# A fused attention and FFN block: y of the last segment placed and its sums spread by TensorE, with a new order of all engines

## Chip, cores and metric

The kernel runs on the 8 cores of one Trainium2 chip. Each core computes two of the sixteen sequences, alone. The metric is the device time of the slowest core in microseconds (us).

## The reference, cut to what matters

Each sequence x has 1024 tokens of 256 channels. The block is an attention with 16 heads of 16 channels and then an FFN of width 704 whose operands are rounded blockwise to FP4:

```
h = layernorm(x) * (1 + ca) + sa
att = softmax(causal(q k^T / 4));  y = att v          # 16 heads
x = x + ga * (y @ w_proj + b_proj)
h = layernorm(x) * (1 + cb) + sb
x = x + gb * (fp4(silu(fp4(h) wg^T) * (fp4(h) wu^T)) wd^T)
```

## The kernel before, in words

**Order.** The work is cut into stages. For every engine a string in ORDER gives the order of its stages by hand, one letter a stage. Nothing is chosen at run time; an engine waits at a stage for the semaphores of that stage, and all behind it waits too. Stages are named here as in the code, without the batch where it is batch 1, the last: proj(3) is the projection of the last pair of token tiles, up(6,0) the first half of "up" of tile 6.

**Attention.** The queries are cut into five segments; the last two have 256 tokens each, and segment 4 is tokens 768 to 1023 of the last batch. Within a segment the heads go in four groups g. For each block kb of 128 keys TensorE makes scores (L1782), ScalarE the exponentials (L1273), GpSimd masks the diagonal blocks (L1084), and TensorE adds the values into the bank psY (L1800). A column of ones beside v yields the sum of the exponentials. The next group's values wait until psY has been copied out.

**y.** ScalarE copies psY to y_raw (y_out, L1282): head j of the group lies in rows 32j to 32j+15, its sum in row 32j+16. SyncE issues four DMAs that put the heads in their rows of y_all, and one that brings the sums to y_sums in a layout of few columns (L997, L998). VectorE takes the reciprocals (y_recip, L1492), a second DMA writes them back as a row for each head (L1005), and for every pair of groups VectorE spreads the rows (L1505) and multiplies y_all (y_norm, L1508). proj(p) on TensorE (L1820) waits for y_norm of both pairs.

**FFN.** A pair p of token tiles goes through proj, the residual and the statistics, ln2, x_quant, x_abs, x_round, x_dequant and xq_T; each of its tiles through gate and up in two halves, h_scale, h_abs, h_round, h_dequant, hq_T, down and res_out. Most of it is interleaved with attention. After the last values what is left is tiles 4 to 7, and for tiles 6 and 7 proj(3), which needs y of segment 4.

**Banks.** Three PSUM banks psW go round among all the uses listed in USES in TensorE's order. A stage that takes a bank waits until the use three before it has been read out. So where a use stands decides which bank it gets and whom it waits for.

**Checks.** `check` on VectorE (L1628) tests all the sums; if one is out of range, a second pass with row maxima runs. It doesn't run with these data. In-order queues matter on SyncE too: all DMAs are issued there.

Of the kernel before, what the change touches and what calls it, by code (L numbers as in the profile page):

```python
# [15 lines left out]
P = 128  # L16
# [1933 lines left out]
```

## Time and profile before

| what | value |
|---|---|
| median of 3 runs | 392.28 us (391.99 to 392.55) |
| profiled execution | 391.59 us, of which the span on core 2, the slowest, is 389.7 us |
| spans of the eight cores | 385.3 to 389.7 us |
| busy: PE, DVE, ACT, POOL | 87%, 71%, 65%, 53% |

The span runs from the first to the last instruction of a core; busy shares are of the span. PE is TensorE's matmuls, PEld its weight loads, DVE VectorE, ACT ScalarE, POOL GpSimd, SPq the DMAs that SyncE issued. All rows below are of core 2.

### The profile page before, as it was taken

Reading aid. Unit: us, or ns where it says so; the run is one execution under the profiler, and the core shown is the slowest. Engines: PE = TensorE matmul, PEld = TensorE weight load, DVE = VectorE, ACT = ScalarE, POOL = GpSimd, SP = SyncE. Lnnn points to the kernel's source line nnn. Section 1 sums busy time; section 2 is a strip of 40 time slices with the busy share of each in tenths; the row PEclk is TensorE's granted clock in tenths of the full one; section 3 lists DMA queues with packets and bytes.
Section 4 is the critical chain, followed back from the end, with each engine's and each line's share of the span. In section 5 each row is a group of like instructions: output and inputs, shape, how many; then the busy total and the mean of one; then the engine's idle time right before and its main releaser. Section 6 shows DMA issues by size and latency. Waiting matters only on the chain. (4 is left out here: it accounts for less than half of the span.)

```text
span 389.7 us, 7802 instructions; the slowest of 8 cores (385.3 to 389.7 us)
## 1 busy us (share of the span) xinstructions
PE 338.6 (87%) x2591; PEld 228.4 (59%) x2591; DVE 278.2 (71%) x542; ACT 252.4 (65%) x390; POOL 205.9 (53%) x323
## 2 busy tenths in 40 slices
PE   0589879899989999999999999899999889757982
PEld 0578434445535465667557767566776657656851
DVE  5532478578676884835979958897998598887860
ACT  1614978999979998956867787655847665222320
POOL 8601355604054628664995686686584466461620
PEclk9996989999999999999999999999999999986997
DMA  7938463524445013435324420001011001100001
GB/s 187 303 82 180 92 152 76 109 61 87 138 111 176 1 23 75 82 67 137 72 45 98 114 61 12 5 27 37 9 32 46 2 9 35 31 0 27 3 0 63
DMA packets 27573, 27.95 MB, mean 72 GB/s; under 512 B 8678, under 2 KB 19588, under 8 KB 27524
## 3 DMA queue, kind: packets, MB, share of 16 engines
q1 hardware_dynamic: 27524, 27.36, 28.5%
q8 instruction: 23, 0.38, 0.4%
q14 instruction: 26, 0.21, 0.2%
HBM read 10.30 MB, written 2.11 MB: 32 GB/s over the span
## 5 line engine op out<-in xcount | busy, mean ns | idle before, releaser
L1279 ACT ACTIVATE prob<-psS 128x1024 f32<-128x1024 f32 (+2 forms) x160 | 146.2, 941 | 32.7 <-PE psS L1795 19.6
L1093 POOL TENSOR_SCALAR_AFFINE_SELECT prob<-prob 128x128 f32<-128x128 f32 (+1 forms) x176 | 66.9, 407 | 66.0 <-ACT prob L1279 65.5
L1752 PE MATMUL psW<-wgu,xqT 128*128 128x352 f32 x384 | 76.7, 347 | 9.8 <-DVE tanh_g L1569 6.2
L1815 PE MATMUL psY<-prob,v_ones 128*17 128x256 f32 (+1 forms) x960 | 80.2, 429 | 5.3 <-POOL prob L1093 5.0
L1752 PEld LDWEIGHTS psW<-wgu,xqT 128*128 128x128 f32 x384 | 64.7, 199 | 18.6 <-issue 10.1
L1795 PE MATMUL psS<-qst,kst 64*128 64x256 f32 (+1 forms) x480 | 64.3, 355 | 2.3 <-ACT prob L1279 1.8
L1795 PEld LDWEIGHTS psS<-qst,kst 64*128 64x128 f32 x480 | 36.3, 185 | 43.2 <-issue 24.5
L1815 PEld LDWEIGHTS psY<-prob,v_ones 128*17 128x17 f32 x960 | 18.5, 96 | 37.2 <-POOL prob L1093 14.1
L844 DVE SCALAR_TENSOR_TENSOR arena<-arena,by_blocks 128x704 f32<-128x704 f32 (+1 forms) x30 | 31.6, 1053 | 1.0
L1752 PE MATMUL psW<-hT,wqkv 128*128 128x512 f32 x96 | 28.6, 439 | 2.8 <-DVE hT L1478 2.8
L1150 POOL TENSOR_TENSOR arena<-arena,h_scales 128x64 f32<-128x64 f32 (+1 forms) x30 | 26.6, 886 | 2.4
L1752 PE MATMUL psW<-wdown,hqT 128*128 128x256 f32 x204 | 27.1, 285 | 0.0
L854 DVE SCALAR_TENSOR_TENSOR arena<-step,arena 128x704 f32<-128x704 bf16 (+1 forms) x22 | 20.3, 921 | 9.1 <-ACT step L849 9.0
L1752 PEld LDWEIGHTS psW<-wdown,hqT 128*128 128x128 f32 x204 | 25.3, 191 | 1.9 <-issue 1.2
L1148 POOL TENSOR_TENSOR arena<-arena,h_step 128x704 f32<-128x704 f32 x15 | 23.3, 1550 | 5.3 <-DVE arena L854 4.6
L839 DVE TENSOR_REDUCE by_blocks<-arena 128x44 f32<-128x704 f32 (+1 forms) x30 | 23.6, 787 | 1.6
L1752 PEld LDWEIGHTS psW<-hT,wqkv 128*128 128x128 f32 x96 | 18.5, 205 | 10.5 <-issue 6.7
L1313 ACT ACTIVATE tanh_g<-psW 128x352 f32<-128x352 f32 x32 | 14.8, 463 | 13.7 <-PE psW L1752 13.7
L833 POOL TENSOR_TENSOR x_res<-x_res,dn_gated 128x256 f32<-128x256 f32 x15 | 12.1, 808 | 21.4 <-DVE dn_gated L1610 21.4
L1569 DVE SCALAR_TENSOR_TENSOR tanh_g<-tanh_g,psW 128x352 f32<-128x352 f32 x32 | 16.5, 517 | 9.7 <-ACT tanh_g L1313 9.3
L1137 POOL TENSOR_SCALAR h_step<-step 128x704 bf16<-128x704 bf16 x15 | 13.6, 909 | 16.7 <-ACT step L849 15.9
L849 ACT ACTIVATE step<-arena 128x704 bf16<-128x704 f32 (+1 forms) x22 | 16.4, 747 | 8.2 <-DVE arena L844 8.1
(150 smaller groups left out, 513.1 us busy)
## 6 DMA issues: line engine op xcount, KB each, us to landing
kst<-parts_k SPq DMA_DIRECT2D x48, 128.0 KB, 2.4
qst<-parts_q SPq DMA_DIRECT2D x48, 128.0 KB, 2.5
x_norm<-x SPq DMA_DIRECT2D x4, 512.0 KB, 5.3
x_res<-x SPq DMA_DIRECT2D x8, 256.0 KB, 3.0
out<-x_res SPq DMA_DIRECT2D x8, 256.0 KB, 2.1
y_all<-y_raw SPq DMA_DIRECT2D x48, 32.0 KB
prob<-w_mod SPq DMA_DIRECT2D x1, 1024.0 KB, 11.0
rows<-mod_dram SPq DMA_DIRECT2D x4, 256.0 KB, 5.1
```

The costliest lines, as they stand in the source:

```text
L839: chain.add(nc.vector.tensor_reduce(amax, by_block(values), AX_X, ALU.max, apply_absolute_value=True)).done()
L844: chain.add(nc.vector.scalar_tensor_tensor(out=by_block(values), in0=by_block(values), scalar=1.0 / BELOW, in1=over_block(inv), op0=ALU.mu ...
L849: return nc.scalar.activation(dst, values, ACT.Abs, scale=TO_STEP)
L854: chain.add(nc.vector.scalar_tensor_tensor(out=values, in0=sizes, scalar=TO_STEP, in1=values, op0=ALU.max, op1=ALU.add))
L1093: ins = nc.gpsimd.affine_select(out=tile, in_=tile, compare_op=ALU.is_ge, fill=0.0, base=0, pattern=[[0, places], [1, P]], channel_multipl ...
L1148: done.add(nc.gpsimd.tensor_tensor(values, values, h_step[:, :], ALU.subtract)).done()
L1150: done.add(nc.gpsimd.tensor_tensor(by_block(dst), by_block(src), over_block(scale), ALU.mult))
L1279: nc.scalar.activation(weights(n, sg, g, kb, r), score_banks(n, sg, g, kb, r), ACT.Exp, scale=D ** -0.5).then_inc(exped, 1)
L1569: nc.vector.scalar_tensor_tensor(out=silu, in0=silu, scalar=1.0, in1=bank(n, "gate", t, s)[:, 0:GUW], op0=ALU.add, op1=ALU.mult).then_inc( ...
L1752: last = nc.tensor.matmul(out_ap, *((a, w) if weight_moves else (w, a)), start=(i == 0), stop=(i == len(todo) - 1))
L1795: last = nc.tensor.matmul(score_banks(n, sg, g, kb, r)[:, t, i * w:(i + 1) * w], kst[rows_of, g, m, kb * P:(kb + 1) * P], qst[rows_of, g, ...
L1815: last = nc.tensor.matmul(psY[j * M:j * M + D + 1, off:off + w], v_ones[:, kb, g * GH + j, :], weights(n, sg, g, kb, r)[:, t, i * w:(i + 1 ...
```

## The change

For segment 4 alone the four y DMAs of each group, y_recip and the DMA behind it, the shuffle and the multiplication in place go. GpSimd builds two selection matrices once (places_of_y). For each pair of groups TensorE multiplies them with y_raw of both groups (y_place, four float32 matmuls of 256 columns into one bank): the left half of the bank gets y in its rows, the right half the sum of the head in each of its 16 rows. VectorE takes the reciprocal of that half and multiplies. The DMA of the sums to y_sums stays, for `check`. y_raw holds two groups side by side, so y_out of a group no longer waits for the DMAs of the one before it.

```diff
+            def places_of_y(n):
+                pool.wait_ge(h_lo, (n + 1) * NH * CC)
+                done = Chain(pool, y_places_made, n // B * 3)
+                done.add(nc.gpsimd.memset(y_places[:, :, :], 0.0)).done()
...
+                done.add(nc.gpsimd.tensor_copy(y_places[:, 0, mid].rearrange("p (j d) -> p j d", d=D),
+                                               of_places[:, :, 0:D]))
+                done.add(nc.gpsimd.tensor_copy(y_places[:, 1, mid].rearrange("p (j d) -> p j d", d=D),
+                                               of_places[:, :, D:D + 1].to_broadcast([P, GH, D])))
...
+            def y_place(n, gg):
+                wait_bank(pe, read, n, free=("y_place", gg))
...
+                pe.wait_ge(y_out, y_unit(n, NSEG - 1, 2 * gg + 1) + 1)
+                many = SEGMENTS[-1][2]
+                for k in range(2):
+                    for g in range(2):
+                        first = GH * D * (1 - g)
+                        last = nc.tensor.matmul(bank(n, "y_place", gg)[:, k * many:(k + 1) * many],
+                                                y_places[:, k, first:first + P], y_raw[:, raw_columns(g, NSEG - 1)],
+                                                start=(g == 0), stop=(g == 1))
...
             def y_norm_(n, gg, sg):
...
+                if sg == NSEG - 1:
...
+                    wait_bank(dve, written, n, ("y_place", gg))
...
+                    done.add(nc.vector.reciprocal(recip_row[:, 0:many], sums)).done()
+                    ins = nc.vector.tensor_tensor(y_all[:, gg, tokens_of(sg)], moved, recip_row[:, 0:many], ALU.mult)
...
             def y_out_moves(n, g, sg):
...
-                for j in range(GH):
-                    row = (g % 2) * GH * D + j * D
-                    sp.dma_start(y_all[row:row + D, g // 2, tokens], y_raw[j * M:j * M + D, 0:many]).then_inc(y_moved, 16)
+                if sg < NSEG - 1:
+                    for j in range(GH):
+                        row = (g % 2) * GH * D + j * D
+                        sp.dma_start(y_all[row:row + D, g // 2, tokens], y_raw[j * M:j * M + D, 0:many]).then_inc(y_moved, 16)
```

The strings of ORDER are new from end to end. What stands where at the end of the attention, decoded from them:

```
TensorE  before: hq_T(1,1) values(4,2,7) gate(3,0) .. up(3,0) scores(4,3,4) .. scores(4,3,5) gate(3,1) up(3,1)
         after:  hq_T(1,1) gate(3,0) .. up(3,0) gate(3,1) scores(4,3,4) scores(4,3,5) .. up(3,1)
TensorE  before: last values, hq_T(2,1) gate(4,0) up(4,0) gate(4,1) down(2) up(4,1) hq_T(3,0) hq_T(3,1)
                 gate(5,0) up(5,0) proj(3) gate(5,1) up(5,1) down(3) xq_T(3)
         after:  last values, hq_T(2,1) y_place(1) gate(4,0) up(4,0) gate(4,1) down(2) hq_T(3,0) hq_T(3,1)
                 up(4,1) proj(3) gate(5,0) up(5,0) gate(5,1) down(3) up(5,1) xq_T(3)
VectorE  before: .. hq_T(2,1) h_round(3) gate(4,0) gate(4,1) up(4,0) y_recip down(2) up(4,1) hq_T(3,0)
                 hq_T(3,1) y_norm(1,4) h_scale(4) proj(3) stats(3) h_round(4) gate(5,0) up(5,0) ln2(3)
                 x_quant(3) gate(5,1) x_round(3) ..; check behind down(4)
         after:  .. h_round(3) hq_T(2,0) hq_T(2,1) y_norm(1,4) gate(4,0) up(4,0) gate(4,1) down(2) hq_T(3,0)
                 hq_T(3,1) up(4,1) h_scale(4) proj(3) stats(3) h_round(4) check gate(5,0) ln2(3)
                 x_quant(3) up(5,0) gate(5,1) x_round(3) ..
VectorE  y_norm(0,4): before between x_round(2) and gate(3,1); after between y_norm(1,3) and h_round(1)
ScalarE  before: gate(3,0) scores(4,3,4) x_abs(2) scores(4,3,5) gate(3,1); after: gate(3,0) scores(4,3,3)
                 gate(3,1) x_abs(2) scores(4,3,4) scores(4,3,5)
ScalarE  before: .. hq_T(2,0) xq_T(2) y_out(3,4) hq_T(2,1); after: xq_T(2) y_out(3,4) hq_T(2,0) hq_T(2,1)
GpSimd   before: ln2_stats(3) h_hold(4) h_dequant(4); after: h_hold(4) ln2_stats(3) h_dequant(4);
         places_of_y between x_hold(3) and res_out(3) of batch 0
TensorE  y_place(0) before xq_T(1), down(0), scores(4,2,4) and proj(2)
```

In TensorE's and VectorE's order the stages ahead of the last values and after them are the same sets as before, but for the new ones and y_norm(0,4)'s place.

## Rows read from the trace of the kernel before

**Rows 1.** Windows of the end: length, busy PE, PEld, DVE, ACT, POOL, PEclk, DMA, GB/s.

```profile
326.11:339.10 12.99, 11.38 (x72) 10.05 (x70) 10.56 (x24) 3.36 (x8) 6.71 (x7) 1.00 0.16 48
339.10:354.92 15.82, 7.09 (x39) 6.61 (x40) 13.28 (x25) 4.70 (x9) 6.87 (x7) 0.87 0.00 1
354.92:361.80 6.88, 6.88 (x25) 6.88 (x26) 4.52 (x8) 1.61 (x3) 2.25 (x2) 0.56 0.11 38
365.83:370.02 4.19, 4.19 (x25) 4.07 (x26) 3.81 (x7) 1.74 (x4) 3.20 (x4) 1.00 0.01 4
```

**Rows 2.** Chain of waits, by time: start, length, what.

```profile
335.76 0.45 DVE recip_row L1505
```

**Rows 3.** Timeline of the last y: start, length, engine, line, operation, idle before it.

```profile
327.81 2.48 SPq L997 DMA_DIRECT2D y_all<-y_raw  x4
...
332.54 0.20 DVE L1492 RECIPROCAL y_recip<-y_sums 128x8 f32<-128x8 f32 x1 [0.32 <-DMA y_sums<-y_raw]
...
336.24 0.43 DVE L1508 TENSOR_TENSOR y_all<-y_all,recip_row 128x256 f32<-128x256 f32 x1
```

**Rows 4.** Groups by line and form: busy in total, mean ns of one.

```profile
L843 DVE RECIPROCAL by_blocks<-h_scales 128x44 f32<-128x44 f32 x16 | 6.8, 428 | 0.6
...
L1610 DVE TENSOR_TENSOR dn_gated<-psW,rows 128x256 f32<-128x256 f32 x16 | 6.7, 417 | 5.1 <-PE psW L1875 3.9 <-PE psW L1752 1.1
...
L1492 DVE RECIPROCAL y_recip<-y_sums 128x8 f32<-128x8 f32 x8 | 1.6, 195 | 0.3 <-DMA y_sums<-y_raw 0.3
...
L1065 POOL MEMSET recip_row<- 128x512 f32 x1 | 0.5, 524 | 0.1
```

**Rows 5.** Timeline, TensorE's float32 matmuls of proj(3).

```profile
336.76 1.97 PE L1827 MATMUL psW<-wproj,y_all 128*128 128x256 f32 x8 [0.19 <-issue]
```

**Rows 6.** Timeline around 300 us, what y_place(0) and y_norm(0,4) meet.

```profile
295.75 0.89 DVE L854 SCALAR_TENSOR_TENSOR arena<-step,arena 128x704 f32<-128x704 bf16 x1
...
297.73 1.27 POOL L1103 TENSOR_TENSOR x_res<-x_res,rows 128x512 f32<-128x512 f32 x1 [4.60 <-DMA x_res<-x]
...
299.99 1.80 POOL L1148 TENSOR_TENSOR arena<-arena,h_step 128x704 f32<-128x704 f32 x1
...
303.68 0.55 PE L1865 MATMUL psW<-ident,arena 128*128 128x128 f32 x3 [2.23 <-POOL arena L1150]
```

**Rows 7.** Timeline at 316 to 326 us, ScalarE and TensorE before the last values.

```profile
316.08 1.02 ACT L1279 ACTIVATE prob<-psS 128x1024 f32<-128x1024 f32 x1 [0.29 <-PE psY L1815]
...
318.91 0.63 ACT L849 ACTIVATE x_step<-arena 128x512 bf16<-128x512 f32 x1 [1.81 <-DVE arena L844]
...
319.58 1.20 PE L1752 MATMUL psW<-wgu,xqT 128*128 128x352 f32 x6 [1.54 <-DVE tanh_g L1569]
...
325.27 0.84 PE L1815 MATMUL psY<-prob,v_ones 128*17 128x256 f32 x16
```

**Rows 8.** Timeline after the last values, the pieces that are laid anew.

```profile
330.57 2.10 PE L1752 MATMUL psW<-wdown,hqT 128*128 128x256 f32 x17
...
332.51 1.13 PE L1752 MATMUL psW<-wgu,xqT 128*128 128x352 f32 x6
...
334.00 0.88 ACT L1329 ACTIVATE hqT<-psW 128x384 fp32r<-128x384 f32 x2 [2.77 <-PE psW L1865]
...
336.58 0.88 DVE L839 TENSOR_REDUCE by_blocks<-arena 128x44 f32<-128x704 f32 x1
...
338.18 0.89 DVE L844 SCALAR_TENSOR_TENSOR arena<-arena,by_blocks 128x704 f32<-128x704 f32 x1
```

**Rows 9.** Timeline of ln2(3) and of check.

```profile
344.67 1.53 POOL L1148 TENSOR_TENSOR arena<-arena,h_step 128x704 f32<-128x704 f32 x1
344.83 2.63 DVE L1529 TENSOR_TENSOR arena<-arena,rows 128x512 f32<-128x512 f32 x2 [0.96 <-ACT arena L1297]
...
365.60 0.32 DVE L1633 TENSOR_SCALAR sums_ok<-y_sums 128x320 f32<-128x320 f32 x1
...
366.89 0.49 DVE L1636 TENSOR_REDUCE sums_fine<-sums_ok 128x1 f32<-128x320 f32 x1
```

More of the change, by code:

```diff
@@ L267, in front @@
             add('act', b, 'v', (p,), [('pe', b, 'v', p)])
+        if (b, hf) == (B - 1, NH - 1):
+            add('pool', b, 'places_of_y', (), [('dve', b, 'h_T', cc, hf) for cc in range(CC)])
         for g in range(NG):
@@ L347, in attention @@
                     'late_consts')] + (know(last_out[-1]) if kb == 0 and last_out else []))
+            placed = sg == NSEG - 1
+            before = last_out[-2] if placed and g else last_out[-1] if last_out else None
             add('act', b, 'y_out', (g, sg), [('pe', b, 'values', sg, g,
-                last_block(sg))] + ([('sp',) + last_out[-1][1:]] if last_out else []))
+                last_block(sg))] + ([('sp',) + before[1:]] if before else []) + (know(('pe', b, 'y_place',
+                0)) if placed and g >= 2 else []))
             last_out.append(('act', b, 'y_out', g, sg))
+            if placed:
+                if g % 2:
+                    add('pe', b, 'y_place', (g // 2,), [('act', b, 'y_out', g, sg), ('pool', b, 'places_of_y')],
+                        bank_until=('dve', b, 'y_norm', g // 2, sg))
+                add('sp', b, 'y_out', (g, sg), [('act', b, 'y_out', g, sg)])
+                if g % 2:
+                    add('dve', b, 'y_norm', (g // 2, sg), [('pe', b, 'y_place', g // 2)] + know(*(('pe', b - 1,
+                        'proj', p) for p in range((q + many) // (2 * P)))))
+                continue
             add('sp', b, 'y_out', (g, sg), [('act', b, 'y_out', g, sg), ('pool', 0, 'late_consts')] + know(*(('pe',
@@ L671, in adaln_block @@
         USES = [(b, name) + unit for _, b, name, unit in plan["pe"]
-                if name in ("w_T", "h_T", "qk", "v", "proj", "xq_T", "gate", "up", "hq_T", "down")]
+                if name in ("y_place", "w_T", "h_T", "qk", "v", "proj", "xq_T", "gate", "up", "hq_T", "down")]
         ORDER = {use: i for i, use in enumerate(USES)}
@@ L1035, in all_stored @@
             def all_stored(passes):
+                for k in range(2):
+                    sp.wait_ge(sums_kept[k], passes * 2 * 16)
                 for slot in range(RES_RING):
@@ L1237, in h_T @@
                 at_least(act, h_lo, (i - 1) * CC + cc + 1)
+                if i and i % (B * NH) == 0:
+                    wait_bank(act, written, n - 1, ("y_place", 1))
                 nc.scalar.activation(h_full[:, cc, :], bank(n, "h_T", cc, hf), ACT.Identity,
@@ L1498, in y_norm_ @@
                 i = last // 2
-                dve.wait_ge(recip_moved, (last + 1) * 16)
-                dve.wait_ge(y_moved, (last + 1) * (GH + 1) * 16)
+                if sg == NSEG - 1:
+                    done = Chain(dve, y_scaled, i * 2)
+                    done.done()
+                    wait_bank(dve, written, n, ("y_place", gg))
+                    wait_last(dve, n - 1, [("proj", p) for p in range(NPAIR)])
+                    many = SEGMENTS[sg][2]
+                    moved, sums = (bank(n, "y_place", gg)[:, k * many:(k + 1) * many] for k in range(2))
+                    done.add(nc.vector.reciprocal(recip_row[:, 0:many], sums)).done()
+                    ins = nc.vector.tensor_tensor(y_all[:, gg, tokens_of(sg)], moved, recip_row[:, 0:many], ALU.mult)
+                    done.add(ins)
+                    dve.wait_ge(y_scaled, i * 2 + 2)
+                    dve.sem_inc(bank_read(n, "y_place", gg), 1)
+                    return
+                dve.wait_ge(recip_moved, recips_to(last + 1) * 16)
+                dve.wait_ge(y_moved, y_moved_to(last + 1))
                 done = Chain(dve, y_scaled, i * 2)
@@ L1915, in _ @@
             stages = {"check": check, "mod_rows": mod_rows, "w_proj": w_proj_, "rows_T": rows_T, "w_T": w_T, "h_T": h_T, "qk": qk, "v": v,
-                      "scores": scores, "values": values, "proj": proj, "xq_T": xq_T, "gate": gate, "up": up,
+                      "scores": scores, "values": values, "y_place": y_place, "proj": proj, "xq_T": xq_T, "gate": gate, "up": up,
                       "hq_T": hq_T, "down": down}
```

84 lines of the change are left out of this document (55 added, 29 removed), and 10 rows, old and new, of the table STAGES.

## The prediction

> **What bounds the kernel now.** I read the windows of the end first, then the chain of waits, then the timeline piece by piece. Up to the last values, which end at 326.11 us (call it T) [rows 7], TensorE is nearly always at work. Behind T come four FFN tiles. In the 12.99 us from T to VectorE's proj(3) at 339.10, TensorE works 11.38 and VectorE 10.56 us; in the 15.82 us from there to the gates of tile 6, VectorE works 13.28 and TensorE only 7.09 us [rows 1]. So the end is set first by both in turn, then by the serial chain of pair 3 on VectorE, then by TensorE. The reader is to see what isn't there: the chain of waits has no DMA among its pieces here. Of y it has VectorE's shuffle at 335.76 us and the product behind it [rows 2]. The first round of DMAs begins at 327.81 us, the reciprocal at 332.54 (after 0.32 us of waiting for the sums), and the product at 336.24 [rows 3], while VectorE was busy with tiles 2 to 4. **The two rounds are hidden.** Their removal is worth 0.32 us at most by itself; what can move the time is the new work and the new order.
>
> **TensorE's new work.** Each y_place is four float32 matmuls of 256 columns. The nearest row has eight such in 1.97 us, 0.25 us each [rows 5], so y_place is 1.0 us, twice 2.0. A lower bound is nothing, where TensorE would idle; an upper one is twice the row's pace, 2.0 us, if the clock were at its half level there. I take 1.0, the row's own pace. "FP8 and Floating Point Precision", section TensorE Precision Notes, of the Trainium skill says that true FP32 takes four passes through the array; four times 256 columns at 2.4 GHz would be 0.43 us a matmul and 1.7 us a y_place, and the sum 0.7 us more for each that is uncovered. The row's 0.25 us speaks against it.
>
> **VectorE's new work.** Before, a pair of groups cost 0.45 (shuffle) + 0.43 (product) + twice 0.20 (reciprocals) = 1.28 us [rows 2, 3]. Now the reciprocal runs over 256 columns rather than 8. The rows have 195 ns for 8 columns and 428 ns for 44, which is 6.5 ns a column [rows 4]; carried on, 256 columns take 0.195 + 248 x 0.0065 = 1.80 us. It is a long way to carry a line: the lower end is a plain pass of 256 columns out of PSUM, 0.42 us [rows 4]; the upper is 428/44 = 9.7 ns a column, 2.5 us. I take 1.80, since both rows are of the same operation. With the product out of PSUM, 0.42 us, a pair is 2.2 us (0.8 to 2.9), 0.9 more than before, 1.9 for both. The page "VectorE: DVE Perf Modes" of the Trainium skill, section Walkthrough: the 8-slice pipeline in each mode, says that Reciprocal is an iterative divide with a repeat count of 8; at the page's clock of 0.96 GHz 256 columns would take 2.1 us, and the sum would be 0.3 us more. It speaks against this change as the rows do.
>
> **The other engines.** GpSimd's memset of 384 columns and two copies of 64 cost 1 us at most, by the 0.52 us of 512 columns [rows 4]; they stand at about 220 us among masks and FFN work on an engine that idles half the time. I take nothing; uncovered, x_dequant(3) of batch 0 and all behind it would be up to 1 us late. SyncE issues 16 y DMAs and four reciprocal DMAs fewer and waits for no reciprocal in segment 4, so the store and load behind them can only come earlier. They are held up elsewhere: GpSimd waited 4.60 us for the load of x_res until 297.73 [rows 6], and that load needs an earlier store. y_out is the same 256 columns.
>
> **The first pair, near 295 us.** y_place(0) and y_norm(0,4) move here, the latter ahead of h_round(1), which ran at 295.75. GpSimd, held by that 4.60 us wait, began h_dequant(1) only at 299.99, and TensorE idled 2.23 us for its end until 303.68 [rows 6]. h_round(1) ended at 296.6, so it has 3.4 us to spare; y_norm(0,4) takes 2.2 of it, and y_place(0)'s 1.0 us goes into the 2.23. Cost nothing; with the cover gone 1.0 on TensorE, or what h_round(1) is later than 300.0.
>
> **Before T.** ScalarE now runs x_abs(2), bound to 318.91 by VectorE, ahead of scores(4,3,4), whose exponentials of 1.02 us ran at 316.08 [rows 7]. The two now end at 319.55 + 2.04 = 321.6 us. Both were there when the values ran from about 320.7, right behind up(3,1), which waited at 319.58 for gate(3,0) on VectorE [rows 7]; that wait stays, since gate(3,0) is still behind x_quant(2). The second half of the values, 0.5 us, would have started at 321.2: T is 0.4 us later. Between nothing, if VectorE's missing y_norm(0,4) leads to slack, and 1.0, one exponential.
>
> **T to proj(3).** In us after T: transposes to 0.5, y_place(1) to 1.5, gate and up(4,0) at 1.13 [rows 8] each to 3.8. ScalarE's two copies of hq_T(2), 0.44 each [rows 8], stand behind y_out now and end at 1.4; VectorE's second half ends at 2.2 and y_norm(1,4) at 4.4. gate(4,1) takes the bank of y_place(1), three uses on, and so waits for it: to 5.5. down(2) is 2.10 to 7.6 [rows 8], six transposes 0.9, up(4,1) 1.13 to 9.7; VectorE is done with it at 10.3, and h_scale(4), 2.5 us from 336.58 to 339.07 [rows 8], ends at 12.8. That proj(3) is now ahead of gate(5,0) and up(5,0) buys nothing, as VectorE reaches it only here. Against 12.99: -0.2 us (from -1.6 with the cheap reciprocal to +0.5 with the dear one).
>
> **proj(3) to the gates of tile 6.** check, 1.78 us from 365.60 to 367.38 [rows 9], moves into the gap in which VectorE waited for ln2(3), and up(5,0) out of it: h_round(4), check and gate(5,0) fill it and 0.3 us more. There ln2(3)'s two products took 2.63 us, the first stretched over GpSimd's subtraction of h_dequant(4), which ended at 346.20 [rows 9]. As h_hold(4) is now ahead of ln2_stats(3), that subtraction ends some 0.9 us earlier, and ln2 gets back 1.0. Behind x_quant(3) two stages of 0.5 us rather than one fill the wait for x_abs: +0.3. Together -0.4 (from -1.0 to +0.7, if ln2 is stretched as before).
>
> **From there on** the order is the same but for check, which was beside TensorE's 4.19 us of gates [rows 1]: nothing.
>
> **Sum:** 0.4 - 0.2 - 0.4 = -0.2 us, 391.4 for the profiled execution's 391.59; that execution lies 0.7 below the median, so the prediction is 392.1. All earlier parts of the order are new too; TensorE has little idle time there to win, and I put +-1.3 us on it.
>
> **Rivals.**
> 1. *A warm clock.* The gates and ups of tile 6 took 6.88 us at a mean granted clock of 0.56; the same 24 matmuls for tile 7 took 4.19 at 1.00 [rows 1]. The level was 1.2 GHz after TensorE had idled most of the way from proj(3). With down(3) and up(5,1) spread out over that gap it may be granted 2.4 GHz: 2.7 us less, 389.4. Against: the idle stretch behind gate(5,1) is as long. 0.17.
> 2. *A cheap reciprocal.* At 0.42 us y_norm(1,4) is 1.4 shorter and gate(4,1) never waits: 390.7. Against: 428 ns for 44 columns. 0.18, with what luck in the early order gives.
> 3. *Slower: h_round(1) becomes the bound.* If y_place(0) is late, VectorE's queue stands at y_norm(0,4) with h_round(1) behind it. From the point where h_round(1) ends after 300.0, each us is one on TensorE at hq_T(1,0), which idled there already; 2.2 us, one y_norm, gives 394.3. For: y_place(0) is behind scores and values; against: 3.4 us of slack. 0.29.
> 4. *Nothing on the path is touched*, as the DMAs were hidden: my forecast. That a DMA round stays is excluded: only that of the sums does, with no reader but check.
>
> **How the numbers follow.** A measurement of this kernel can tell 0.2%, 0.8 us. No change (391.5 to 393.1) 0.36; faster, rivals 1 and 2, 0.35; slower 0.29. The likeliest case's own range is 391.3 to 393.0. The range runs from 390.0, most of rival 1's way, to 394.3, rival 3.
>
> **What would show it.** Right: reciprocals of 256 columns near 1.8 us; y_place 1.0 us; hq_T(1,0) at about 303.7; T at 326.5; 12.8 us from T to proj(3), 15.4 on to tile 6's gates, with these near 6.9 us. Wrong: those gates at 4.2 us, a wait of VectorE before y_norm(0,4) of over 1 us, or T off by more than 1.3 us, which would mean that the order upstream decides.

## The result and the profile after

The changed kernel takes **396.24 us** in the median of 4 runs (395.07 to 397.79), the kernel before 392.13 (391.70 to 392.55, 4 runs). The ratio is 1.0116, 95% interval 1.0095 to 1.0137. (Executions in which the cores of one die ran long at a lower clock are left out of all ratios and means.) I had forecast 392.1 us, with 394.3 as the upper end: the kernel is slower, by more than my slower rival gave. The profiled execution took 396.16 us; its slowest core, 5, has a span of 394.4 us, the eight cores 387.1 to 394.4.

First what stands at 292 to 306 us on core 5, the timeline of the changed kernel (start, length, engine, line, operation, idle before it), against [rows 6]. y_out(1,4) begins within 0.07 us of where it did on core 2 before, so the times can be laid beside each other.

```profile
290.18 0.37 SPq L989 DMA_DIRECT2D x_res<-x  x1
...
291.97 1.23 PE L1822 MATMUL psW<-wgu,xqT 128*128 128x352 f32 x6
...
292.45 0.37 ACT L1341 ACTIVATE y_raw<-psY 128x256 f32<-128x256 f32 x1
...
294.49 0.89 DVE L869 TENSOR_REDUCE by_blocks<-arena 128x44 f32<-128x704 f32 x1
...
294.97 1.99 PE L1900 MATMUL psW<-y_raw,h_full 128*128 128x256 f32 x8
...
295.22 1.27 POOL L1150 TENSOR_TENSOR x_res<-x_res,rows 128x512 f32<-128x512 f32 x1
...
295.41 1.12 DVE L871 TENSOR_SCALAR h_scales<-by_blocks 128x44 f32<-128x44 f32 x1
...
297.03 0.89 DVE L874 SCALAR_TENSOR_TENSOR arena<-arena,by_blocks 128x704 f32<-128x704 f32 x1
...
298.78 1.76 DVE L1561 RECIPROCAL recip_row<-psW 128x256 f32<-128x256 f32 x1
...
300.57 0.42 DVE L1562 TENSOR_TENSOR y_all<-psW,recip_row 128x256 f32<-128x256 f32 x1
...
301.21 0.89 DVE L884 SCALAR_TENSOR_TENSOR arena<-step,arena 128x704 f32<-128x704 bf16 x1 [0.21 <-DVE y_all L1562]
...
302.19 1.53 POOL L1195 TENSOR_TENSOR arena<-arena,h_step 128x704 f32<-128x704 f32 x1 [2.58 <-DVE arena L884]
...
305.99 0.55 PE L1950 MATMUL psW<-ident,arena 128*128 128x128 f32 x3 [1.05 <-POOL arena L1197]
```

Read it from the bottom. TensorE's hq_T(1,0), at 303.68 before, is at 305.99 and waits 1.05 us for GpSimd's h_dequant(1). That now waits 2.58 us for VectorE's h_round(1) (L884), which ran at 295.75 before [rows 6] and at 301.21 now. Directly ahead of it stand the reciprocal and the product, 2.2 us; VectorE didn't wait for y_place(0), which had ended at 296.96. But the last step of h_scale(1) (L874) is itself late: it begins at 297.03, behind an up(1,1) at 291.97. And res_bias(2) (L1150) ran at 295.22 without a wait. The 4.60 us wait for the load of x_res [rows 6] is gone, and the slack that I read from it with it.

That slack was core 2's own. In the same execution of the kernel before, the other seven cores waited 1.7 to 3.2 us for that load, and h_dequant(1) (L1148) began 5.3 to 6.3 us behind y_out(1,4), not 7.5 as on core 2. These are the lines of core 3, where h_dequant(1) already waited for h_round(1), and of core 5, where it began at the median of the cores, 6.25 us behind y_out(1,4):

```profile
293.45 1.29 POOL L1103 TENSOR_TENSOR x_res<-x_res,rows 128x512 f32<-128x512 f32 x1 [1.68 <-DMA x_res<-x]
...
296.48 1.53 POOL L1148 TENSOR_TENSOR arena<-arena,h_step 128x704 f32<-128x704 f32 x1 [0.83 <-DVE arena L854]
```

```profile
297.17 1.41 POOL L1103 TENSOR_TENSOR x_res<-x_res,rows 128x512 f32<-128x512 f32 x1 [3.24 <-DMA x_res<-x]
...
299.56 1.53 POOL L1148 TENSOR_TENSOR arena<-arena,h_step 128x704 f32<-128x704 f32 x1
```

Next 318 to 323 us of core 5 of the changed kernel, against [rows 7]:

```profile
318.55 1.76 POOL L1197 TENSOR_TENSOR arena<-arena,h_scales 128x64 f32<-128x64 f32 x2
...
318.93 1.93 DVE L874 SCALAR_TENSOR_TENSOR arena<-arena,by_blocks 128x512 f32<-128x512 f32 x1
...
320.89 0.63 ACT L879 ACTIVATE x_step<-arena 128x512 bf16<-128x512 f32 x1 [2.99 <-DVE arena L874]
...
321.55 1.29 PE L1822 MATMUL psW<-wgu,xqT 128*128 128x352 f32 x6 [2.50 <-DVE tanh_g L1637]
...
322.77 1.91 PE L1885 MATMUL psY<-prob,v_ones 128*17 128x256 f32 x16
```

and the same piece on core 2, where TensorE was granted its full clock throughout this piece:

```profile
319.16 2.31 POOL L1197 TENSOR_TENSOR arena<-arena,h_scales 128x64 f32<-128x64 f32 x2
...
319.54 0.69 DVE L874 SCALAR_TENSOR_TENSOR arena<-arena,by_blocks 128x512 f32<-128x512 f32 x1
...
320.26 0.63 ACT L879 ACTIVATE x_step<-arena 128x512 bf16<-128x512 f32 x1 [1.76 <-DVE arena L874]
...
320.93 1.20 PE L1822 MATMUL psW<-wgu,xqT 128*128 128x352 f32 x6 [1.27 <-DVE tanh_g L1637]
```

One instruction of x_quant(2) takes 1.93 us on one core and 0.69 on the other. In the kernel before it took 1.93 us on all eight cores, so the stretch itself is nothing new. TensorE's wait for gate(3,0) was 1.54 us before [rows 7]; now it is 2.50 and 1.27. On the six cores with the long wait the granted clock then stood at 1.2 GHz for 3.4 us, and the sixteen values matmuls took 1.91 us (0.84 for the last sixteen before [rows 7]). On cores 2 and 4 it stayed at 2.4 GHz.

The end of core 5, windows (length, then busy time and instructions of PE, PEld, DVE, ACT, POOL, then clock, DMA, GB/s): from the last values (T) to proj(3), on to the gates of tile 6, these gates, and down(6):

```profile
329.58:343.00 13.42, 12.71 (x78) 11.62 (x78) 10.33 (x20) 3.42 (x8) 5.51 (x6) 1.00 0.13 41
...
343.00:357.83 14.83, 8.49 (x44) 6.79 (x43) 13.24 (x29) 3.96 (x7) 7.15 (x7) 0.77 0.00 1
357.83:362.22 4.39, 4.32 (x24) 3.77 (x24) 3.92 (x9) 2.11 (x4) 1.22 (x1) 1.00 0.18 63
376.87:381.58 4.71, 4.71 (x13) 3.34 (x14) 2.20 (x4) 0.00 (x0) 0.00 (x0) 0.64 0.16 56
```

Against [rows 1], T to proj(3) is 13.42 us (12.99 before), the next stretch 14.83 (15.82), the gates of tile 6 are at full clock, 4.39 (6.88), but down(6) is not. Down(4) had the same form and number of matmuls:

```profile
362.33 3.05 PE L1960 MATMUL psW<-x_norm,h_full 128*128 128x256 f32 x12
...
376.87 4.71 PE L1960 MATMUL psW<-x_norm,h_full 128*128 128x256 f32 x12 [1.33 <-ACT h_full L1378]
```

So the slowest core after is behind the slowest before by: -0.1 us at y_out(1,4) (292.45 for 292.52), +1.3 at y_out(2,4) (313.52 for 312.19), +3.5 at T (329.58 for 326.11), +3.9 at proj(3), +2.9 at the gates of tile 6, +2.1 at those of tile 7 (367.88 for 365.83), and +4.7 at the end.

Since one core is a thin basis, I use two summaries from here on. For each kernel's profiled execution, the median over the eight cores of five stretches in us (y_out(1,4) to y_out(2,4), on to y_out(3,4), on to VectorE's proj(3), all three from start to start; then to the end of xq_T(3) on VectorE, and to the end of the last down). And over its timed runs, the mean and the standard deviation (sd) of the spans of all cores. The kernel before was timed again beside each group of experiments, so it has a range:

```
                       y1-y2 y2-y3 y3-proj -xqT  -down | mean span, sd | ratio to before, interval
before                  18.5  14.0   13.0   15.8  27.2 | 388.2-388.8, 1.3-1.6
after                   21.1  16.1   13.3   15.1  27.1 | 391.1, 2.2 | 1.0116 1.0095-1.0137
e1  round first         20.7  15.5   13.4   14.9  28.5 | 391.7, 1.9 | 1.0092 1.0055-1.0128
e2  quarter reciprocals 19.6  14.9   12.7   15.0  27.2 | 389.3, 2.1 | 1.0032 1.0006-1.0058
e4  order alone         25.3  16.2   13.1   15.2  26.6 | 397.5, 2.8 | 1.0255 1.018-1.033
e5  change, old order   20.6  13.9   14.7   15.7  27.4 | 392.4, 1.3 | 1.0099 1.0069-1.0130
e6  one-pass selection  21.1  16.1   13.0   15.1  26.9 | 391.7, 2.2 | 1.0095 1.0059-1.0132
e7  before + TensorE    19.1  13.9   13.1   16.1  27.2 | 389.3, 1.5 | 1.0006 0.9986-1.0026
e8  before + VectorE    19.0  14.0   13.0   15.9  27.4 | 389.5, 1.6 | 1.0018 0.9990-1.0046
e9  exponentials first  21.1  14.7   13.7   15.1  27.3 | 392.3, 1.7 | 1.0090 1.0057-1.0124
e10 gate first          21.1  16.4   13.4   15.1  27.9 | 392.1, 2.6 | 1.0105 1.0067-1.0143
e11 order alone, mended 18.3  15.3   12.8   15.0  26.4 | 389.2, 2.0 | 1.0065 1.0041-1.0088
e12 both cheap          19.9  14.9   12.7   15.1  27.1 | 389.1, 2.1 | 1.0032 1.0009-1.0055
e13 before + both       19.4  14.0   13.0   15.9  27.5 | 389.8, 1.2 | 1.0015 0.9995-1.0034
e14 quarter, pair 0     19.6  16.1   13.4   15.1  27.3 | 390.8, 1.9 | 1.0071 1.0046-1.0096
e15 quarter, pair 1     21.1  16.1   12.5   15.2  26.9 | 391.6, 2.2 | 1.0099 1.0063-1.0136
e16 before + late       18.5  14.0   14.6   15.8  27.1 | 390.2, 1.3 | 1.0050 1.0034-1.0066
e17 gate and exp. first 21.1  14.3   13.9   15.1  28.4 | 391.9, 2.4 | 1.0129 1.0095-1.0163
e18 new tail on before  19.1  14.0   13.8   15.3  26.5 | 388.2, 2.0 | 1.0006 0.9987-1.0025
e19 e11, exp. first     18.3  15.7   12.7   15.2  26.2 | 388.8, 2.1 | 1.0051 1.0029-1.0073
```

### The profile page after: what moved, and what is told of

Read it like the earlier page. It is cut to its first block and busy times, and to the rows that moved or that the text cites. A ratio compares the mean times of both kernels' runs of the same rounds, so it can differ in the third digit from the quotient of the medians.

```text
span 394.4 us, 7808 instructions; the slowest of 8 cores (387.1 to 394.4 us)
## 1 busy us (share of the span) xinstructions
PE 344.6 (87%) x2607; PEld 232.2 (59%) x2607; DVE 271.6 (69%) x536; ACT 253.2 (64%) x390; POOL 204.8 (52%) x326
## 5 line engine op out<-in xcount | busy, mean ns | idle before, releaser
L1328 ACT ACTIVATE prob<-psS 128x1024 f32<-128x1024 f32 (+2 forms) x160 | 145.6, 941 | 36.8 <-PE psS L1865 18.3
L1140 POOL TENSOR_SCALAR_AFFINE_SELECT prob<-prob 128x128 f32<-128x128 f32 (+1 forms) x176 | 63.4, 388 | 71.1 <-ACT prob L1328 70.8
L1822 PE MATMUL psW<-wgu,xqT 128*128 128x352 f32 x384 | 74.1, 336 | 8.3 <-DVE arena L1648 2.5
L1822 PEld LDWEIGHTS psW<-wgu,xqT 128*128 128x128 f32 x384 | 61.3, 189 | 19.1 <-issue 10.5
L1822 PE MATMUL psW<-wdown,hqT 128*128 128x256 f32 x204 | 28.7, 296 | 3.7 <-DVE tanh_g L1637 3.5
L1822 PEld LDWEIGHTS psW<-wdown,hqT 128*128 128x128 f32 x204 | 26.6, 200 | 5.5 <-issue 4.2
L1197 POOL TENSOR_TENSOR arena<-arena,h_scales 128x64 f32<-128x64 f32 (+1 forms) x30 | 28.6, 954 | 2.3
L874 DVE SCALAR_TENSOR_TENSOR arena<-arena,by_blocks 128x704 f32<-128x704 f32 (+1 forms) x30 | 28.4, 946 | 1.0
L1184 POOL TENSOR_SCALAR h_step<-step 128x704 bf16<-128x704 bf16 x15 | 14.7, 977 | 24.0 <-ACT step L879 23.3
L884 DVE SCALAR_TENSOR_TENSOR arena<-step,arena 128x704 f32<-128x704 bf16 (+1 forms) x22 | 19.3, 878 | 8.6 <-ACT step L879 8.2
L869 DVE TENSOR_REDUCE by_blocks<-arena 128x44 f32<-128x704 f32 (+1 forms) x30 | 23.6, 787 | 2.2 <-DVE arena L1648 0.4
L1822 PEld LDWEIGHTS psW<-hT,wqkv 128*128 128x128 f32 x96 | 18.5, 204 | 10.5 <-issue 6.9
L1648 DVE TENSOR_TENSOR arena<-tanh_g,psW 128x352 f32<-128x352 f32 x32 | 16.5, 514 | 7.9 <-PE psW L1822 7.3
## 6 DMA issues: line engine op xcount, KB each, us to landing
prob<-w_mod SPq DMA_DIRECT2D x1, 1024.0 KB, 13.7
```

The lines of the kernel that those rows point to most:

```text
L869: chain.add(nc.vector.tensor_reduce(amax, by_block(values), AX_X, ALU.max, apply_absolute_value=True)).done()
L874: chain.add(nc.vector.scalar_tensor_tensor(out=by_block(values), in0=by_block(values), scalar=1.0 / BELOW, in1=over_block(inv), op0=ALU.mu ...
L884: chain.add(nc.vector.scalar_tensor_tensor(out=values, in0=sizes, scalar=TO_STEP, in1=values, op0=ALU.max, op1=ALU.add))
L1140: ins = nc.gpsimd.affine_select(out=tile, in_=tile, compare_op=ALU.is_ge, fill=0.0, base=0, pattern=[[0, places], [1, P]], channel_multipl ...
L1197: done.add(nc.gpsimd.tensor_tensor(by_block(dst), by_block(src), over_block(scale), ALU.mult))
L1328: nc.scalar.activation(weights(n, sg, g, kb, r), score_banks(n, sg, g, kb, r), ACT.Exp, scale=D ** -0.5).then_inc(exped, 1)
```

## The experiments

**e1: h_round(1) ahead of y_norm(0,4).** Only VectorE's order:

```diff
-  h_scale(1) y_norm(1,3) y_norm(0,4) h_round(1)
+  h_scale(1) y_norm(1,3) h_round(1) y_norm(0,4)
```

> The changed kernel with h_round(1) ahead of y_norm(0,4) on VectorE, nothing else. Theory A (y_norm(0,4), with its reciprocal of 1.76 us, holds up h_round(1), h_dequant(1) and TensorE's hq_T(1,0), and the later idle time also costs clock): h_dequant(1) begins 1 to 2 us earlier, the last values end 1 to 4 us earlier, 392.5 to 395. Theory B (the new order loses elsewhere, before x_quant(2) or in it): within 0.5 us of the changed kernel, 396.

Measured 1.0092, whose interval overlaps the changed kernel's: Theory A's time didn't come, though h_dequant(1) begins 1.75 us earlier. From y_out(1,4), h_round(1) now ends 7.2 us on rather than 9.7, but hq_T(1,0) begins at 13.3 instead of 13.6, and TensorE no longer waits ahead of it: its own queue, with y_place(0) and the up(1,1) that was moved in, is nearly as long. Two bounds lie within 0.3 us of each other, so freeing one gives little.

**e2: a quarter of the reciprocal.** 64 of 256 columns; the division of the others is left out.

```diff
-  nc.vector.reciprocal(recip_row[:, 0:many], sums)
+  nc.vector.reciprocal(recip_row[:, 0:64], sums[:, 0:64])
```

> The changed kernel, with the reciprocal over 64 of the 256 columns of each half bank only; it leaves out the division of the other 192. It takes 1.2 us from each of the two y_norm stages. Theory A: both are on the path, 1.5 to 4 us faster than the changed kernel, 392 to 394.5. Theory B: the stages are covered, within 0.5 us of it.

Measured 1.0032: 0.8% or 3.3 us come back for twice 1.20 us less work (0.56 us for 64 columns). All three stretches up to proj(3) shrink, by 1.5, 1.3 and 0.6 us. In the middle one no division stands; there the clock fell on two cores only, not on six, which e14 shows to be largely chance.

**e4: the new order with the DMAs of before**, y_recip and y_norm of segment 4 set in where the DMAs allow.

```diff
   SyncE: .. y_out(0,4) y_recip(3,3)
+         y_recip(0,4)
          load_res(2) row_max(4,3) y_out(1,4) ..
```

> The kernel before, both rounds of DMA kept, with the new order of all engines; only the stages that the DMAs need are put where they can't stall (reciprocals behind their DMAs, y_norm(0,4) ahead of gate(3,1), y_norm(1,4) behind up(4,1)). Theory A: the new work and its place are the cause, so this is within 1 us of the kernel before, 391.5 to 393. Theory B: the new order itself costs, 394.5 to 396.5.

Measured 1.0255, and it says nothing about the order. The load of x_res stood behind my y_recip(0,4) on SyncE and began only at 298.95 us on core 3, and TensorE waited:

```profile
298.95 0.48 SPq L959 DMA_DIRECT2D x_res<-x  x1
...
308.51 0.90 PE L1865 MATMUL psW<-ident,arena 128*128 128x128 f32 x3 [5.30 <-POOL arena L1150]
```

**e11: the same, mended**: that DMA behind y_out(1,4), as before.

```diff
   SyncE: .. y_recip(3,3)
-         y_recip(0,4)
          load_res(2) row_max(4,3) y_out(1,4)
+         y_recip(0,4)
```

> The run of the new order with the kernel before's DMAs again, but with SyncE's second DMA of y(0,4) behind y_out(1,4), as before, so that the load of x_res doesn't stand behind it. In the first such run that load began at 298.95 us, and TensorE idled 5.3 us for h_dequant(1). Theory M (the new order itself costs nothing; the loss of the first such run was that queue): 392 to 394 us, and y_out(1,4) to y_out(2,4) 19 to 20 us. Theory N (the new order itself loses, with or without the DMAs): 396 us or over.

Measured 1.0065, between my two theories. The stretches behind y3 and the first one are shorter than before (18.3, 12.8, 15.0, 26.4), the one ahead of T longer (15.3 for 14.0). The mean over the cores is only 0.9 us above the kernel before timed beside it, but the cores lie further apart (2.0 for 1.6 us), and the slowest sets the time. Two things here bear on the changed kernel. h_scale(1)'s last step is late here too (3.5 us behind y_out(1,4) for 1.5), and the first stretch is none the longer. And TensorE's wait for gate(3,0) is 2.5 us on all eight cores, while the clock is low ahead of T on one only.

**e5: the change in the order of before**: y_place(0) behind proj(2), y_norm(0,4) behind the statistics of pair 2, y_place(1) behind hq_T(3,1).

```diff
   TensorE: .. proj(2)
+           y_place(0)
   VectorE: .. proj(2) stats(2)
+           y_norm(0,4)
            gate(2,0) ..
   TensorE: .. hq_T(3,1)
+           y_place(1)
```

> The changed kernel with the order of the kernel before; y_place(0) behind proj(2) and y_norm(0,4) behind ln2_stats(2), where VectorE idled 2.3 us; y_place(1) behind hq_T(3,1). Theory A: y_norm is covered there, TensorE's two y_places of 2.0 us cost up to 2 in all: 392 to 394. Theory C (the added engine work itself is the loss, wherever it stands): 395 to 396.5.

Measured 1.0099: a loss nearly as large comes without the new order, 2.1 us in the first stretch and 1.7 in the one ahead of proj(3). The timeline of core 2 shows how the first comes about:

```profile
298.92 1.89 PE L1900 MATMUL psW<-y_raw,h_full 128*128 128x256 f32 x8
...
302.33 1.03 ACT L1328 ACTIVATE prob<-psS 128x1024 f32<-128x1024 f32 x1 [3.43 <-PE psS L1865]
...
303.05 1.75 DVE L1561 RECIPROCAL recip_row<-psW 128x256 f32<-128x256 f32 x1
...
305.47 0.72 PE L1822 MATMUL psW<-wgu,xqT 128*128 128x352 f32 x3 [1.51 <-DVEq L1565]
```

y_place holds up the scores, and ScalarE waits 3.43 us for them; then TensorE waits 1.51 us for the bank that VectorE's y_norm gives back. TensorE and VectorE pay one after the other. Theory C's time came (395 to 396.5; measured 396.95).

**e7, e8, e13: the costs without the tie, in the kernel before.** e7 issues proj(2)'s matmuls twice (+2.0 us of TensorE), e8 adds a reciprocal of 128x256 ahead of h_round(1) (+1.76 us of VectorE), e13 both.

```diff
-  for t in range(2):
+  for t in [0, 1] * (2 if (n, p) == (B - 1, 2) else 1):
...
   done.add(nc.vector.tensor_tensor(y, y, recip, ALU.mult))
+  if (n, sg, gg) == (B - 1, 3, 1):
+      nc.vector.reciprocal(recip_row[:, HALF // 2:HALF], wproj[:, 0, :])
```

> The kernel before, with the four float32 matmuls of proj(2) issued twice into the same bank: 2.0 us more of TensorE near 298 us, nothing else. Theory P: they shorten no idle time or only part of the 2.2 us before hq_T(1,0): 1 to 2 us slower, 393.5 to 394.5. If that idle time covers them, as the prediction had it: within 0.5 us, 392.5.

> The kernel before, with one more reciprocal of 128x256 (into unused columns) behind y_norm(1,3), ahead of h_round(1): 1.76 us more of VectorE at the place where the change puts y_norm(0,4), nothing else. Theory V: 1.5 to 2.5 us slower, 394 to 395. If h_round(1)'s slack of 3.4 us covers it, as the prediction had it: within 0.5 us, 392.5.

> The kernel before with both probes at once, proj(2)'s float32 matmuls twice (+2.0 us of TensorE near 298 us) and one more 128x256 reciprocal ahead of h_round(1) (+1.76 us of VectorE). Alone they cost +0.2 and +0.7 us. Theory A (each engine has its own cover there): together 0.9 us at most, 394.0 us. Theory C (they use one cover, as VectorE's chain feeds TensorE's next stage): 1.5 to 3 us, 394.6 to 396 us.

Measured 1.0006, 1.0018 and 1.0015, each interval with 1 in it. The spans of all cores are finer: their mean rises by 0.5, 0.7 and 1.5 us against the kernel before timed beside them, and the first stretch by 0.6, 0.5 and 0.9. (Some 0.5 us can be noise: e18 below, the same program up to T as before, has 19.0 for 18.5.) So most of the 3.8 us of e13 is covered in the kernel before, but not all. In the changed kernel the cover wasn't there.

**e16: the same reciprocal at the second place**, behind y_norm(1,4), ahead of h_scale(4) (the condition above with segment 4).

> The kernel before with one more 128x256 reciprocal (1.76 us) behind y_norm(1,4), ahead of h_scale(4). Theory R (VectorE is the bound from the last y_out to proj(3), so what is added there shows whole): 13.0 becomes 14.7 us, the kernel 394.0 to 394.5 us. Theory S (it is covered there too, as near 298 us): 393.2 us at most.

Measured 1.0050 (1.0034 to 1.0066), and 13.0 became 14.6 us: 1.6 of the 1.76 us show, so there is next to no cover there.

**e14, e15: one quarter reciprocal each.** e14 cuts the first pair's, e15 the second's, as in e2.

> The changed kernel with the reciprocal of the first pair of groups over 64 of 256 columns (the rest of that division is left out), that of the second pair whole. Both cut together gave 1.8 us in the mean over the cores, 391.1 to 389.3. Theory P (the first reciprocal is the dear one, since h_round(1) stands behind it and TensorE's hq_T(1,0) behind that): 1.2 us or more of it comes back here, y_out(1,4) to y_out(2,4) 19.6 instead of 21.1 us. Theory Q (the loss is at the second pair, between the last y_out and proj(3)): below 0.6 us here.

> The changed kernel with the reciprocal of the second pair over 64 columns (the rest of that division is left out), that of the first whole. Theory P: 0.6 us or less comes back, all of it from the last y_out to proj(3), 13.3 to 12.7 us. Theory Q: 1.2 us or more.

e14 takes 1.4 us out of the first stretch and nothing elsewhere, e15 0.8 out of the one ahead of proj(3). In the ratio (1.0071 and 1.0099 for 1.0116) the first gives the more, but the intervals overlap. The low clock ahead of T is on seven cores in e14 and on five in e15, for six in the changed kernel and two in e2. But up to T, e14 is the same program as e2, and e15 the same as the changed kernel, since the second pair's reciprocal stands behind T. So two and seven cores came of the same instructions, in one execution each on two chips. On core 3 of both, with the same wait for gate(3,0), from y_out(2,4) to y_out(3,4) (first e2, TensorE's wait and the window, then e14; the clock stands ahead of the last two numbers):

```profile
322.47 1.20 PE L1822 MATMUL psW<-wgu,xqT 128*128 128x352 f32 x6 [2.51 <-DVE tanh_g L1637]
314.43:329.36 14.93, 12.33 (x132) 8.68 (x132) 13.44 (x21) 9.42 (x15) 9.70 (x12) 1.00 0.01 2
```

```profile
318.13 2.10 PE L1823 MATMUL psW<-wgu,xqT 128*128 128x352 f32 x6 [2.51 <-DVE tanh_g L1638]
310.09:326.14 16.05, 13.54 (x132) 9.72 (x132) 12.84 (x21) 9.42 (x15) 9.61 (x13) 0.89 0.01 2
```

**e6 and e12: selection in one pass.** y_raw and the matrices as fp32r; e12 has e2's edit as well.

```diff
-  y_raw = sb("y_raw", [HALF])
+  y_raw = sb("y_raw", [HALF], F32R)
```

> The changed kernel with y_raw and the selection matrices rounded for TensorE's reduced float32 (fp32r), so that each selection matmul is one pass; y is rounded a little more. y_place falls from 2.0 to about 0.5 us. Theory P (TensorE's selection matmuls are on the path at both places): y(1,4) to y(2,4) falls from 21.0 to about 19.5 us, the whole by 2 to 4 us, 392 to 394. Theory V (only VectorE's reciprocals count): less than 0.7 us.

> The changed kernel with both new costs cut: the selection matmuls in one pass (fp32r) and the reciprocal over 64 of 256 columns (the division of the other columns is left out). Theory A (the new work on VectorE and TensorE is the whole loss, the order costs nothing): 392 to 393 us. Theory B (VectorE's reciprocal is 2.4 us of the loss, TensorE's part is hidden and 1 to 2 us are the order's): 393.5 to 394.5 us, as with the reciprocal alone.

y_place falls from 1.99 to 0.74 us, and nothing changes: 1.0095, and with the short reciprocals 1.0032 as in e2. In this order, with h_round(1) behind y_norm(0,4), TensorE's part is hidden behind VectorE's. Whether it counts once h_round(1) is freed, as e1 suggests, was not tested (e1's and e6's edits together).

**e9, e10, e17: who is late ahead of T.** e9 puts x_abs(2) behind scores(4,3,4) on ScalarE, e10 gate(3,0) ahead of x_quant(2) on VectorE, e17 both.

```diff
   ScalarE (e9):
-  x_abs(2) scores(4,3,4)
+  scores(4,3,4) x_abs(2)
   VectorE (e10):
-  x_quant(2) gate(3,0)
+  gate(3,0) x_quant(2)
```

> The changed kernel with x_abs(2) behind scores(4,3,4) on ScalarE, as in the order before. If the exponential behind x_abs(2) costs what the prediction put on it: y(2,4) to y(3,4) 0.4 us shorter, and 1 to 2.5 us where TensorE's clock then stays up; 394 to 396. If not, no change of that stretch.

> The changed kernel with VectorE's gate(3,0) ahead of x_quant(2). In the trace of the changed kernel TensorE idles 2.50 us for that gate, at 321.6 us of core 5, and its granted clock is at 1.2 GHz for 3.4 us behind it on six of eight cores; on cores 2 and 4, where it stays at 2.4 GHz, the last two y_out are 13.7 rather than 16.2 us apart. Theory K (the idle time and the clock behind it are 2.4 us of the loss): all cores come to 13.7 to 14.5 us from y_out(2,4) to y_out(3,4), and the kernel gains 1.5 to 2.4 us on the changed one, 393.9 to 394.7 us. Theory L (VectorE is full, the gate's place only moves the wait to x_quant(2) and xq_T(2)): same time within 0.8 us, 396.2.

> The changed kernel with gate(3,0) ahead of x_quant(2) on VectorE and, at once, x_abs(2) behind scores(4,3,4) on ScalarE. With the first alone TensorE no longer waited for the gate, but then 2.27 us for the exponentials, which stood behind x_abs(2); with the second alone y_out(2,4) to y_out(3,4) fell from 16.2 to 14.7 us. Theory K2 (two orders together make the idle time in which the clock falls): 13.7 us or less on nearly all cores, and 2 us off the changed kernel, 394.2 us. Theory L: 14.7 us and the rest comes back later, since h_dequant and x_quant(2) are then late: 395.5 us or over.

In e10 TensorE's wait for the gate is gone and another has its place, for the exponentials behind x_abs(2), on core 5:

```profile
319.58 1.93 DVE L874 SCALAR_TENSOR_TENSOR arena<-arena,by_blocks 128x512 f32<-128x512 f32 x1
...
322.08 1.92 ACT L1328 ACTIVATE prob<-psS 128x1024 f32<-128x1024 f32 x2
...
323.14 1.97 PE L1885 MATMUL psY<-prob,v_ones 128*17 128x256 f32 x16 [2.27 <-ACT prob L1328]
```

e9 alone takes 1.4 us out of the stretch (14.7) and is no faster (1.0090). With both edits the stretch is 14.3 us and the clock is low ahead of T on one core rather than six. Yet the whole is no faster (1.0129): 0.6 us more goes into the way to proj(3), and low stretches of 3.4 us between 366 and 383 us, which three cores had, are now on five.

**e18, e19: is there something to win?** e18 is the kernel before with the new order behind the last values alone, e19 is e11 with e9's edit.

> The kernel before, with its DMAs and its order up to the last values, and the new order behind them (TensorE, VectorE, ScalarE from gate(4,0), GpSimd's h_hold(4)). From the stages of the run of the new order with DMAs: last y_out to proj(3) 12.8 instead of 13.0 us, on to xqT(3) 15.0 instead of 15.8, on to the last down 26.4 instead of 27.2. Theory T (the new order gains behind the last values and loses ahead of them): 0.8 to 1.6 us faster than before, 390.8 to 391.6 us. Theory U (what it gains there is given back by the granted clock later): within 0.5 us of before.

> The new order with the kernel before's DMAs (as mended) and x_abs(2) behind scores(4,3,4) on ScalarE, as before. Theory T: y_out(2,4) to y_out(3,4) 14.0 instead of 15.3 us, and with the gain behind it 391 to 392.3 us, no slower than before. Theory V (the rest of the order's loss lies upstream of y_out(1,4)): 392.5 to 394 us, with y_out(1,4) still 0.5 to 1 us later than before.

Neither gains. e18 is level with before (1.0006): from proj(3) on it is 1.2 us shorter, but 0.8 longer ahead of it, and the cores scatter by 2.0 us. e19 (1.0051, 393.82 us) didn't bring its stretch down at all; its time is Theory V's, and y_out(1,4) was 1.1 us later than before (median of the cores, 293.6 for 292.5). No version here beats the kernel before.

## Why the prediction was wrong

In short: the step that failed is the first pair near 295 us, whose cost the prediction set at nothing; measured it is 2.6 us. The stretch before T was sized at 0.4 and took 2.1. The other steps missed by 0.5 us or less in the median.

**"TensorE's new work": mis-sized, and nearly harmless.** The term was 1.0 us a y_place; it is 1.99. I read eight records as eight matmuls [rows 5]. The code of proj(3) issues four, two tiles by two halves of the channels, and each float32 matmul leaves two records, so one takes 0.50 us; in e6, where y_raw is fp32r, each matmul leaves one. "FP8 and Floating Point Precision", section TensorE Precision Notes, of the Trainium skill has four passes for FP32; the 1.7 us that I estimated by it and put aside was nearer. The one-pass form took 0.74 / 4 = 0.19 us, 2.7 times less. e6 shows that little hangs on it in this order: 0.3 us ahead of proj(3).

**"VectorE's new work": right.** 1.757 us for the reciprocal (1.80 forecast), 0.424 for the product.

**"The first pair, near 295 us": the step that failed.** It set the cost at nothing, since h_round(1) had 3.4 us to spare. That slack was read on core 2 alone, where it was largest: on the other cores h_round(1) ended 0.1 to 2.1 us ahead of h_dequant(1), and the median is 2.1. Two things, moreover, the new order didn't keep. GpSimd's wait for the load of x_res, against which the slack was measured, went, on every core: on core 5 the load went out at 290.18 us, on core 2 before at 294.67. In the median res_bias(2) began 2.8 us behind y_out(1,4) rather than 3.4. And h_scale(1)'s last step began 4.6 us behind y_out(1,4) instead of 1.5 (median of the cores both times). Of those 3.1 us, 2.1 are there at its first step (L869), behind the later up(1,1), and 0.9 are L871, 1.12 us for the 0.19 it took before. So h_round(1) ended 9.7 us behind y_out(1,4) rather than 4.1, and the stretch to y_out(2,4) grew by 2.6 us. e7, e8 and e13 show that cover for most of the work was there in the old order; e14 that 1.4 us of the 2.6 come back with three quarters of the first reciprocal. The late h_scale(1) costs nothing by itself: e11 has it and a first stretch of 18.3 us. It is the new work behind it that does, in either order (18.5 to 20.6 in the old, 18.3 to 21.1 in the new). Rival 3 had h_round(1) as the bound, with the deciding point (its end after 300.0; it ended at 302.10) and a price of 2.2 us. Its trigger, a late y_place(0) that VectorE waits for, didn't come. I gave it 0.29, having compared the old place of h_round(1) with the new work.

**"Before T": +0.4 forecast, +2.1 measured** in the median. I had ScalarE's exponentials late and the wait for gate(3,0) unchanged. It grew from 1.54 to 2.50 us on six cores. That is 0.9 us, and it comes with the order: e11 has the wait without the new work, and six cores of e2 have it with the full clock and take 14.9 us. The other 1.2 us are the low clock on six cores, which I had priced nowhere ahead of T. What brings it there is not shown. It doesn't follow from the wait alone, as e11 and e2 have the wait and mostly keep the clock, and it differs as much between e2 and e14, which are the same up to T, as between e2 and the changed kernel. Cores 2 and 4, at 13.7 us, gained another 1.2 because x_quant(2) wasn't stretched there.

**"T to proj(3)": -0.2 forecast, +0.3 measured.** gate(4,1) waited for the bank as said (0.59 us), but as y_place(1) is 1.0 us longer, the reciprocal began 2.66 us behind T (332.24) rather than 2.2. e15 and e16 confirm that VectorE's work there counts nearly in full.

**"proj(3) to the gates of tile 6": right in sign.** -0.7 in the median to xqT(3) (-0.4 forecast).

**Rival 1, the warm clock**, came true and paid little: tile 6's gates took 4.4 us on most cores rather than 4.5 to 6.9, median 5.45. But the gap behind them, in which VectorE is the bound, grew from 4.9 to 5.65 us. It was counted as 2.7 us, from core 2 again, where they had taken longest; TensorE's time there was worth 0.3.

**The last miss: one core in eight sets the time.** The medians of the spans differ by 2.2 us (388.2 and 390.4), the slowest by 4.7. The rest is the end of core 5: down(6) at a mean clock of 0.64 took 4.71 us rather than 3.02, and from the last down to the end of the span it took 8.3 us, 7.2 on core 2 before. Two other cores had the first, none of the eight so much of the second, so part of the 4.7 is this execution's own. Over the timed runs the spread of the cores went from 1.3 to 1.6 us to 2.2. It is there without the new work (e11: 2.0) and not without the new order (e5: 1.3), so it belongs to the order. Much of it is there early: at y_out(1,4) the eight cores of a profiled execution have an sd of 0.9 to 2.7 us in the thirteen with the new order (median 1.5), and 0.7 to 1.3 in the seven with the old (median 0.8). e18, with the order's tail alone, has 2.0 over its runs, but in its trace the spread came between y_out(1,4) and y_out(2,4) (0.8 to 1.9), where its order is that of before. Which stage brings it was not found.

**The sum of the causes.** By the ratios, the order alone costs 0.65% (e11), the change alone 0.99% (e5), both 1.16%: they don't add. By stretches, the first nearly adds (+2.1 for the change, -0.2 for the order, +2.6 for both), and the third is where the new order pays: with it that stretch grows by 0.3 us instead of e5's 1.7. Within the changed kernel three quarters of both reciprocals are 0.8% of the 1.16 (e2), TensorE's selection nothing measurable (e6).

**Upstream**, where I had put +-1.3 us: y_out(1,4) is 0.9 us earlier in the median (291.6 for 292.5), within that. Over the experiments with the same order the median is anywhere from 290.6 to 293.6, so this is chance too. The sign that I named, T off by more than 1.3 us, came (329.58 for 326.5), but it didn't mean what I said: the loss lies between 292 us and T. That SyncE's load could only come earlier was right, and took part of the cover away.

## What to carry to other kernels

Cover belongs to a place in one order. When the order is new as well, work out afresh when the covered stage and the covering wait will stand, above all where the cover is itself a wait for a DMA that the change sets free. Read a slack on every core: the slowest core had 3.4 us, the median one 2.1. Work that passes from one engine to another and holds a bank is to be summed along that chain: near 298 us, e13's untied costs added 0.9 us to the first stretch, e5's tied ones, set a little later, 2.1. Before an edit is credited with a clock, look for two runs that are the same program up to that point. Count instructions in the code before dividing a row's time by its records. And where the metric is the slowest of several cores, ask of an order how far it lets the cores drift apart, too.

## What the runs showed of the hardware

**VectorE and GpSimd exclude each other.** On core 5 GpSimd's multiplication began at 318.92 and took 1.38 us, and VectorE's, from 318.93, took 1.93. On core 2 they began at 319.53 and 319.54; there it was VectorE's that took 0.69 and GpSimd's 1.94:

```profile
319.53 1.94 POOL L1197 TENSOR_TENSOR arena<-arena,h_scales 128x704 f32<-128x704 f32 x1
319.54 0.69 DVE L874 SCALAR_TENSOR_TENSOR arena<-arena,by_blocks 128x512 f32<-128x512 f32 x1
```

"SBUF — State Buffer", section SBUF: two separate sides, of the Trainium skill says of the pair of ports that the two share that whichever starts first has it for the whole instruction, and the other blocks. The trace agrees that one of the two is served first and the other is lengthened, by 1.2 us (VectorE) or 0.6 us (GpSimd). In its records, though, GpSimd starts first both times, by 8 ns on core 5 and 5 ns on core 2. Over all profiled cores of all kernels here GpSimd won wherever its record led by 6 ns or more (154 cores), and VectorE wherever it led by 4 or 5 ns (6 cores). TensorE's next wait is 2.50 or 1.27 us by it. That is one way in which eight cores with the same program come to differ.

**The reciprocal** takes 1.757 us for 256 columns and 0.558 for 64, 6.2 ns a column. The 2.1 us that I estimated from "VectorE: DVE Perf Modes", section Walkthrough: the 8-slice pipeline in each mode, of the Trainium skill is too long by a fifth.

**A low clock moves, and comes and goes.** In the changed kernel six cores had a stretch at 1.2 GHz ahead of T and three a late one, between 366 and 383 us. With e17 it was one and five, with e1 four and six, with e2 two and one. And e14, the same as e2 up to T, has it on seven cores there. An edit that takes idle time away at one place can't be credited with the clock there before the later places, and a second execution, have been looked at.
